# Graph attention layer on eight cores: four steps of sign buffer instead of two, two steps signed between the stages, and six of VectorE's sign tiles given to ScalarE

### Which function is being tuned?

```python
h = jnp.einsum('ni,hif->hnf', x, W)
s1 = jnp.einsum('hnf,hf->hn', h, a1)
s2 = jnp.einsum('hnf,hf->hn', h, a2)
scores = jax.nn.leaky_relu(s1[:, :, None] + s2[:, None, :], negative_slope=0.2)
scores = jnp.where(adj[None] > 0, scores, -9e15)
att = jax.nn.softmax(scores, axis=-1)
out = jnp.einsum('hnm,hmf->hnf', att, h)
out = jnp.transpose(out, (1, 0, 2)).reshape(N, 512)
return _layernorm(x + jax.nn.elu(out), axis=-1)
```

### What does the change do?

The kernel gets four sign buffers; two of them lie where the split weights lay, which are free once the last matmul of stage one is done. ScalarE signs three tiles each of steps 6 and 7 between the stages, in between its `high_pos` of units 1 to 3, and in the main loop it signs step s + 4 where it signed step s + 2; `high_pos` keeps its place in the loop. In steps 8, 24, 40, 56, 72 and 88 VectorE signs no tile, and ScalarE signs all four.

```diff
-    SIGNS, RING = 2, 4
+    SIGNS, EARLY_STEPS, RING = 4, 6, 4
     def dve_tiles(s):
-        return 0 if s < RING + SIGNS else 1
+        return 0 if s < EARLY_STEPS or s % 16 == 8 else 1
...
-            sign = sb("sign", [P, SIGNS, G, R], i8)
+            sign = sb("sign", [P, 2, G, R], i8)
...
+            more_signs = w_hl[:].rearrange("p l k c -> p (l k c)").bitcast(i8)[:, 0:2 * G * R] \
+                .rearrange("p (s t n) -> p s t n", s=2, t=G)
+            def sign_of(s):
+                at = s % 2 if s < RING else (s - RING) % SIGNS
+                return sign[:, at] if at < 2 else more_signs[:, at - 2]
...
                 def start_signs(s):
-                    if s >= SIGNS:
+                    if 2 <= s < EARLY_STEPS:
+                        act.wait_ge(pos_ready, s - 1)
+                    elif 2 <= s < 2 * SIGNS:
+                        act.wait_ge(h_done, MT)
+                    elif s >= 2 * SIGNS:
                         act.wait_ge(pos_ready, s - SIGNS + 1)
...
-                for u in range(1, RING // UPS + U_AHEAD):
-                    high_pos(u)
+                start_signs(EARLY_STEPS)
+                sign_tile(EARLY_STEPS, 1)
+                sign_tile(EARLY_STEPS, 2)
+                high_pos(1)
+                sign_tile(EARLY_STEPS, 3)
+                start_signs(EARLY_STEPS + 1)
+                sign_tile(EARLY_STEPS + 1, 1)
+                high_pos(2)
+                sign_tile(EARLY_STEPS + 1, 2)
+                high_pos(3)
+                sign_tile(EARLY_STEPS + 1, 3)
                 for s in range(RING, STEPS):
                     u = s // UPS + U_AHEAD
                     if s % UPS == UPS - 1 and u < UNITS:
                         high_pos(u)
                     if s + SIGNS < STEPS:
                         signs(s + SIGNS)
...
                 def signs(s):                      # VectorE
-                    if s >= SIGNS:
-                        dve.wait_ge(pos_ready, s - SIGNS + 1)
                     if not dve_tiles(s):
                         dve.sem_inc(sign_dve, 1)
                         return
+                    if s < 2 * SIGNS:
+                        dve.wait_ge(h_done, MT)
+                    else:
+                        dve.wait_ge(pos_ready, s - SIGNS + 1)
```

More of the change, by code:

```diff
@@ L439, in sign_tile @@
                     h, g = divmod(s, GROUPS)
-                    last = nc.scalar.activation(sign[:, s % SIGNS, t, :], s1_b[:, h % 2, :], ACT.Sign,
+                    last = nc.scalar.activation(sign_of(s)[:, t, :], s1_b[:, h % 2, :], ACT.Sign,
                                                 bias=s2p[:, 0, g * G + t, h:h + 1])
@@ L504, in _ @@
                     s, t = early(m)
-                    if 0 <= s < RING + SIGNS and t == 0:
+                    if 0 <= s < EARLY_STEPS and t == 0:
                         start_signs(s)
-                    if 0 <= s < RING + SIGNS and dve_tiles(s) <= t < G:
+                    if 0 <= s < EARLY_STEPS and dve_tiles(s) <= t < G:
                         sign_tile(s, t)
-                for u in range(1, RING // UPS + U_AHEAD):
-                    high_pos(u)
+                start_signs(EARLY_STEPS)
[9 more added lines that the diff above has]
+                sign_tile(EARLY_STEPS + 1, 3)
                 for s in range(RING, STEPS):
@@ L516, in _ @@
                         signs(s + SIGNS)
-                    h, g = divmod(s, GROUPS)
                 hints["act"] = act.mark_branch_hint_location()
@@ L581, in signs @@
                         return
+                    if s < 2 * SIGNS:
+                        dve.wait_ge(h_done, MT)
+                    else:
+                        dve.wait_ge(pos_ready, s - SIGNS + 1)
                     dve.wait_ge(row_loaded[h % 2], 16 * (h // 2 + 1))
                     for t in range(dve_tiles(s)):
-                        last = nc.vector.tensor_scalar(sign[:, s % SIGNS, t, :].bitcast(u8), s1_b[:, h % 2, :],
+                        last = nc.vector.tensor_scalar(sign_of(s)[:, t, :].bitcast(u8), s1_b[:, h % 2, :],
                                                        s2p[:, 1, g * G + t, h:h + 1], float(BOTH), ALU.is_lt, ALU.mult)
@@ L601, in pos_mask @@
                     dve.wait_ge(sign_act, s + 1)
-                    nc.vector.scalar_tensor_tensor(out=words(pos, s % RING), in0=words(sign, s % SIGNS), scalar=POS * EACH_BYTE,
+                    nc.vector.scalar_tensor_tensor(out=words(pos, s % RING), in0=sign_of(s).rearrange("p t n -> p (t n)").bitcast(u32), scalar=POS * EACH_BYTE,
                                                    in1=near_words(s), op0=ALU.bitwise_xor,
```

### Where does the old version spend its time?

How to read it: one execution, slowest core, us unless ns; L and a number is a source line. 1 busy time by engine, 2 the same in 40 slices (tenths; PEclk the granted TensorE clock), 3 DMA queues, 4 the chain that set the end, 5 groups by cost and what they waited for, 6 DMA issues and landing times. The chain is left out here.

```text
span 446.0 us, 13436 instructions; the slowest of 8 cores (439.2 to 446.0 us)
## 1 busy us (share of the span) xinstructions
PE 408.0 (91%) x5570; PEld 330.5 (74%) x5570; DVE 417.2 (94%) x718; ACT 348.4 (78%) x522; POOL 26.3 (6%) x33
## 2 busy tenths in 40 slices
PE   2989899999999999989999999999999999999920
PEld 0444344444444499989999999999999999999920
DVE  2989999999898999999999999999999999999993
ACT  4145444677677559999999999999999999999721
POOL 0000000000000000011011011011011001003000
PEclk9999999999999999999999999999999999999975
DMA  7958999979995262211272202202202202100012
GB/s 201 276 174 245 309 310 301 291 256 293 291 296 201 95 159 51 61 20 32 62 152 43 61 5 47 63 3 49 61 2 51 62 1 51 26 3 2 3 72 74
DMA packets 47825, 53.04 MB, mean 119 GB/s; under 512 B 32992, under 2 KB 33040, under 8 KB 47760
## 3 DMA queue, kind: packets, MB, share of 16 engines
q1 hardware_dynamic: 47760, 52.13, 41.1%
HBM read 44.14 MB, written 7.99 MB: 117 GB/s over the span
## 5 line engine op out<-in xcount | busy, mean ns | idle before, releaser
L440 ACT ACTIVATE sign<-s_b,s2p 128x768 int8<-128x768 f32 x294 | 249.9, 920 | 3.7 <-DVE pos L603 3.6
L965 PE MATMUL psum<-ring,pos 128*128 128x130 f16 x2304 | 162.9, 219 | 5.7 <-DVE neg L616 5.2
L965 PE MATMUL psum<-vn,neg 128*128 128x130 f16 x2304 | 161.8, 220 | 0.0
L931 PE MATMUL psum<-w_hl,ring 128*128 128x512 f16 x576 | 139.0, 395 | 9.0 <-DVE ring L533 8.8
L965 PEld LDWEIGHTS psum<-ring,pos 128*128 128x128 fp8e4 x2304 | 138.9, 97 | 8.4 <-issue 7.5
L965 PEld LDWEIGHTS psum<-vn,neg 128*128 128x128 fp8e4 x2304 | 138.2, 98 | 0.0
L931 PEld LDWEIGHTS psum<-w_hl,ring 128*128 128x128 f16 x576 | 54.8, 100 | 72.9 <-issue 16.1
L603 DVE SCALAR_TENSOR_TENSOR pos<-sign,near 128x768 uint32<-128x768 uint32 x96 | 91.1, 949 | 0.8 <-ACT sign L440 0.7
L402 ACT ACTIVATE ring<-vn 128x512 f16<-128x512 f32 x48 | 29.9, 626 | 35.6 <-PE psum L931 28.6
L584 DVE TENSOR_SCALAR sign<-s_b,s2p 128x768 uint8<-128x768 f32 x90 | 55.5, 616 | 0.0
L422 ACT ACTIVATE vn<-big 128x520 f16<-128x520 f32 x48 | 30.7, 640 | 19.7 <-DVE big L566 19.6
(11 more groups left out here) (80 smaller groups left out, 175.5 us busy)
## 6 DMA issues: line engine op xcount, KB each, us to landing
vn<-in_x_c SPq DMA_DIRECT2D x24, 512.0 KB, 6.9
work<-in_adj_t SPq DMA_DIRECT2D x20, 384.0 KB, 6.9
adj_more<-in_adj_t SPq DMA_DIRECT2D x18, 384.0 KB, 7.1
weighed_rows<-big SPq DMA_DIRECT2D x24, 260.0 KB, 6.1
big<-weighed_rows SPq DMA_DIRECT2D x24, 260.0 KB, 3.8
s_b<-in_adj_t SPq DMA_DIRECT2D x10, 384.0 KB, 7.4
s_b<-s_rows SPq DMA_DIRECT2D x8, 384.0 KB, 3.8
vn<-in_x_own SPq DMA_DIRECT2D x6, 256.0 KB, 5.9
```

The source lines that it names most:

```text
L440: last = nc.scalar.activation(sign[:, s % SIGNS, t, :], s1_b[:, h % 2, :], ACT.Sign, bias=s2p[:, 0, g * G + t, h:h + 1])
L931: last = nc.tensor.matmul(psum[:, h_bank(m), :], x_hl[:, m % XS, xh, k, :], w_hl[:, wh, k, :], start=k == 0 and n == 0, stop=k == KT - 1 a ...
L965: last = nc.tensor.matmul(acc_of(h, j, side), mask[:, s % RING, t, j * P:(j + 1) * P].bitcast(f8), values, start=first and j == rows[0], s ...
```

### What were the times without the change?

| what | value |
|---|---|
| time, median of 3 runs | 444.6 us (442.94 to 444.81) |
| profiled execution, its own time | 447.75 us |
| span of its slowest core (the trace read here) | 446.0 us (all cores 439.2 to 446.0) |
| busy in the span: PE, DVE, ACT, POOL | 408.0, 417.2, 348.4, 26.3 us |
| busy from 260 to 300 us, inside stage two: PE, DVE, ACT | 38.66, 39.97, 39.01 of 40 us |
| first matmul of stage two | 155.49 us |

### What happened to the run time?

New time over old: 0.9952, so close to no change.

The changed kernel takes 442.1 us (median; comparable runs 441.78 to 442.39) against 444.6 us; the ratio is 0.9952 with a 95% interval of 0.9937 to 0.9968, so 1.4 to 2.8 us are gained. A fifth run took 461.0 us, with two cores at a granted clock of 0.92 where the others had 0.97 to 0.98; such runs and cores are left out here and in the experiments. The span of the slowest core went from 446.0 to 439.9 us, but that pair says little: before the change the first matmul of stage two starts between 149.3 and 155.5 us on the eight cores, after it between 148.8 and 151.4 us.

What follows compares the result with a forecast made beforehand. VectorE was taken to set stage two's pace, ScalarE following closely. About 4 us saved on VectorE, less 3 us given back at low_pos, left 1 us: 444.6 - 1.0 = 443.6 us, range 441.0 to 445.6 us.

Steps and rivals of the forecast that it cites:

- Who bounds the stage: Stage two: VectorE sets the pace at 2.79 us a step; ScalarE follows closely, standing still 0.05 us a step.
- The gain of 4 us, of which 3.7 us for six tiles: VectorE's list in stage two: six sign tiles fewer, at most 0.61 us each, and probably the last wait.
- the last wait: VectorE's wait of 0.67 us at the end of stage two, predicted probably to go.
- The loss of 3 us at `low_pos`: Stage two: ScalarE falls some 3 us behind over 80 steps, VectorE waits at low_pos; 3 us given back.
- VectorE's pace: Stage two after the change: VectorE at 2.75 us a step against ScalarE's 2.79 us.
- The bad ending: low_pos waits exceed the whole 4 us, full buffers idle ScalarE by its former 3.4 us: about 447 us; slower, chance 0.07.

### Why the change gains 2.2 us in stage two, and where the prediction missed

**The main cause.** VectorE's list of work set the pace of stage two, and the change made that list shorter, while ScalarE took the work over without holding VectorE up for long. The time fell from 444.6 to 442.1 us; stage two on VectorE (from the start of `pos`, the mask, of step 4 to that of step 95) took 253.9 us before and takes 251.6 us after. Before, on core 0, VectorE's one wait over 0.15 us in that stretch was the last, 0.67 us for ScalarE's signs. The kernel with all of the change but the left-out tiles takes 253.1 us there; the kernel before with the left-out tiles alone takes 254.8 us. Neither part gives the gain alone: the tiles are worth 1.5 us on top of the buffers and cost 0.9 us without them. The room for them comes from the idle time between the stages: with the change, but steps 6 and 7 signed after the `high_pos` and not in between, stage two takes 255.8 us, 4.1 us more, about the five tiles of ScalarE (0.84 us each) that no longer fill idle time.

Step by step, the start of `pos` against core 0 of the kernel before (us, negative is earlier, counted from step 4):

| step | the change, core 0 | the change, core 4 | the change with `high_pos` earlier, core 0 |
|---|---|---|---|
| 7 | -0.17 | +0.72 | -0.18 |
| 10 | -0.54 | +0.36 | -0.54 |
| 28 | -0.30 | +0.01 | -0.89 |
| 43 | -0.83 | -0.51 | -1.41 |
| 58 | -1.16 | -0.84 | -1.74 |
| 73 | -1.46 | -1.18 | -2.08 |
| 76 | -1.12 | -1.14 | -2.08 |
| 91 | -1.64 | -1.66 | -2.59 |
| 95 | -2.16 | -2.18 | -3.11 |

The last column is the undisturbed saving: 0.18 us at the start, 2.4 us in six jumps of 0.33 to 0.53 us at the left-out tiles, and 0.5 us at the last `pos`. The change itself gives back 0.9 of these 3.1 us.

**Who bounds the stage.** The prediction said that VectorE sets the pace and ScalarE follows closely. That held: with four buffers and no tile left out, ScalarE still waits 2.5 us for `pos`, VectorE nowhere waits as long as 0.15 us, and the stage shortens by only 0.8 us.

**The gain of 4 us, of which 3.7 us for six tiles.** The prediction took six times a sign tile's 0.61 us and the last wait off VectorE's list. That was too large. The six tiles gave 2.4 us, because a tile's duration of 0.61 us isn't what its absence saves. A tile of 0.61 us occupies only 0.53 us of the list, from start to start, and four of the six stood between `pos` and the `neg` that reads it. Timeline of VectorE after the change, first with the tile and then without:

```profile
205.80 0.95 DVE L625 SCALAR_TENSOR_TENSOR pos<-sign,near 128x768 uint32<-128x768 uint32 x1
206.67 0.61 DVE L606 TENSOR_SCALAR w_hl<-s_b,s2p 128x768 uint8<-128x768 f32 x1
207.20 0.95 DVE L638 TENSOR_SCALAR neg<-pos 128x1536 uint32<-128x1536 uint32 x1
...
211.29 0.95 DVE L625 SCALAR_TENSOR_TENSOR pos<-w_hl,near 128x768 uint32<-128x768 uint32 x1
212.35 0.96 DVE L638 TENSOR_SCALAR neg<-pos 128x1536 uint32<-128x1536 uint32 x1
```

From `pos` to `neg` it is 1.40 us with the tile and 1.06 us without: 0.34 us saved, since `neg` now waits for `pos` to be written. At the other two (steps 40 and 88) a gather stands between them and the full 0.53 us is saved. The last wait of VectorE, 0.67 us, fell to 0.2 us, now for TensorE, which had run its last 288 matmuls, six steps, without a break in 16.69 us. That is 2.78 us a step, hardly less than VectorE's 2.79 us after the change (below), so as an estimate from these two numbers a still shorter list for VectorE would gain under 1 us before TensorE held it up; no run tried it.

**The loss of 3 us at `low_pos`.** The prediction had VectorE's `low_pos`, the remainder of a unit's values, wait for ScalarE's `high_pos`, which rounds them. This was the step that was mis-sized most. Its mechanism is there: with signs four steps ahead, `high_pos` stands behind two steps more of signs in ScalarE's list, and on core 0 `low_pos` waits for it (timeline of VectorE after the change):

```profile
185.22 0.70 DVE L669 SCALAR_TENSOR_TENSOR ring<-ring,big 128x520 f16<-128x520 f16 x1 [0.18 <-ACT ring L463]
...
218.95 0.70 DVE L669 SCALAR_TENSOR_TENSOR ring<-ring,big 128x520 f16<-128x520 f16 x1 [0.24 <-ACT ring L463]
...
353.06 0.70 DVE L669 SCALAR_TENSOR_TENSOR ring<-ring,big 128x520 f16<-128x520 f16 x1 [0.25 <-ACT ring L463]
```

But it cost 0.9 us: with `high_pos` one step of signs earlier these waits are gone on every core, and stage two took 250.7 us where it takes 251.6 us. On core 4 no such wait is seen: there VectorE had lost 0.81 us to a late load of a unit ahead of step 5, which most likely gave ScalarE the lead that it lacked on core 0. The other cores fit that (0.88 us lost to the load and no wait on core 6, 0.51 us and one wait on core 3), and cores 0 and 4 take equally long in the end.

The error came from VectorE's pace. The prediction had VectorE at 2.75 us a step against ScalarE's 2.79 us, from 68 tiles in a window of 190 us, a count in which one tile is 0.04 us a step. A steadier reading is the distance of two `low_pos`, or of the two `high_pos` that they wait for, 48 steps apart: steps 26 and 74, between which each engine meets three of the left-out tiles. Timeline of core 4, VectorE before the change:

```profile
221.20 0.69 DVE L647 SCALAR_TENSOR_TENSOR ring<-ring,big 128x520 f16<-128x520 f16 x1
...
356.14 0.69 DVE L647 SCALAR_TENSOR_TENSOR ring<-ring,big 128x520 f16<-128x520 f16 x1
```

The same after the change, with ScalarE:

```profile
219.74 0.64 ACT L463 ACTIVATE ring<-big 128x520 f16<-128x520 f32 x1
220.73 0.69 DVE L669 SCALAR_TENSOR_TENSOR ring<-ring,big 128x520 f16<-128x520 f16 x1
...
353.83 0.64 ACT L463 ACTIVATE ring<-big 128x520 f16<-128x520 f32 x1
354.51 0.70 DVE L669 SCALAR_TENSOR_TENSOR ring<-ring,big 128x520 f16<-128x520 f16 x1
```

VectorE took 134.94 / 48 = 2.811 us a step before and takes 133.78 / 48 = 2.787 us after; ScalarE takes 134.09 / 48 = 2.794 us after, as forecast. So VectorE was slower than the 2.79 us that the count gave, and the left-out tiles made it faster by less than forecast. ScalarE falls behind by 0.007 us a step and not by 0.04 us: 0.3 us in 48 steps and 0.6 us from step 14 to step 86, where 3 us over 80 steps were forecast.

**The sum.** 4 us less 3 us gave 443.6 us; 3.1 us less 0.9 us is what stage two shows, and 442.1 us was measured, inside the range of 441.0 to 445.6 us. Both terms were too large, the gain by 0.9 us and the loss by 2.1 us. That the time is only 1.5 us from the forecast is in part luck, as the two errors have opposite effects. The bad ending, ScalarE idle again for full buffers, did not come: with the change ScalarE doesn't wait for `pos` at all from 155 to 415 us on cores 0 and 4.

### What carries over to other kernels?

When three engines are all busy, take the pace of each from two marks far apart in its own list (start to start of the same instruction, with equal shares of the moved work between them). Here a difference of 0.007 us a step decided who waited, and a count in a window can't show it. A tile taken out saves the distance of starts that it filled, less what it hid: 0.33 to 0.53 us here, not its duration of 0.61 us. Moving work to the follower paid here only with room made for it first: idle time ahead of the stage, worth 4.1 us, and buffers to keep the lead. When an order of signs further ahead is chosen, look at what else stands in that engine's list behind them; moving that one instruction up was worth 0.9 us more.

### What did the runs show of the hardware?

Taking an instruction out from between two VectorE instructions of which the second reads the first saved 0.34 us, not 0.53 us. Starts lie 0.87 us apart when the next instruction is independent (`pos` and a sign tile, at 205.80 and 206.67 us above), and 1.06 us apart when it waits for the result by a semaphore (`pos` and `neg`, at 211.29 and 212.35 us): 0.19 us more. The independent instruction starts 0.08 us before the recorded end of the one ahead. The Trainium skill, VectorE: DVE Perf Modes, section "The DRAIN you can't avoid", says that the next operation doesn't start until the pipeline has emptied, that one that isn't held starts earlier, and that in a chain of copies a semaphore after each costs nothing extra. The early start in this trace agrees with the second of these. The wait for the neighbour's result does cost 0.19 us here, against an independent neighbour; no chain of copies was run, and for this kernel the measurement decides.
